# Masked residual kernel on one core: mask loaded by batch in 8 KB rows, converted in place, weights selected once, last group in K slices

### What is the reference?

```python
# x (32, 32, 512) f32, coeff (32,) f32, cond (32,) i32 in 0..15, mask (32, 512, 512) i32 in {0, 1},
# W (512, 512), b (512,), weights (16, 32, 32) f32
def L0(h, W, b, coeff, mask):
    output = einsum('bsi,oi->bso', h, W) + b
    sign = (2 * mask - 1).astype(float32)
    diff = einsum('bsi,bio->bso', h, sign)
    return output + diff * coeff[:, None, None]

def L1(x, weights, condition):
    return einsum('bct,bcd->bdt', x, weights[condition])

x = x + L0(x, W, b, coeff, mask)
x = x + L1(x, weights, cond)
```

### What does the change do?

The mask is loaded one batch at a time. The 512 input channels are split as 4p+t, so that partition p holds channels 4p to 4p+3 and one row of a load is 8 KB, contiguous in HBM; W and x are transposed with the same split. The buffer holds four groups (16 loads), the conversion writes its floats over the integers, and a slot is free again when the products of its group are done. The sign product has a PSUM bank of its own, and the coefficient is applied when that bank is added. x stays in SBUF for all groups and takes bias, linear, sign and second product in place, and the output is stored from it. The weights of all groups are selected in one series of matmuls at the start, in one matrix `bd` for each group. The small inputs are loaded as single rows and spread by a matmul. The last group is loaded in slices of the contraction (two slots of t, then one, then the last in two column halves). The loops are unrolled, and stores go out on the queue of the loads. In the diff, removed lines are mostly left out, since they stand above.

```diff
...
+    RING = 4
+    HALF = D // 2
...
-    mask_v = mask.rearrange("(g b) (t p) o -> g t p b o", b=BG, p=P)
+    mask_v = mask.rearrange("n (p t) o -> n p t o", t=T)
+    tail_v = mask[BG * LAST:BG * G, :, :].rearrange("b (p t) o -> p b t o", t=T)
...
+        raw = sb("raw", [P, RING * BG, T, D], I32)
+        xs = sb("xs", [P, G, D])
...
+        sel = sb("sel", [P, J, BG, G, C])
+        bd = sb("bd", [P, G, P])
...
+        lin = [pb("lin0", [P, D]), pb("lin1", [P, D])]
+        sg = [pb("sg0", [P, D]), pb("sg1", [P, D])]
+        mix = [pb("mix0", [P, D]), pb("mix1", [P, D])]
...
+        def signs(first, n, t0, t1, lo, hi):
+            return raw[:, first:first + n, t0:t1, lo:hi].bitcast(F32)
...
-            for n, (lo, w) in enumerate(PIECES):
+            load_x(0)
+            load_mask(0, 0)
+            load_mask(0, 1)
+            load_x(1)
+            load_mask(0, 2)
+            load_mask(0, 3)
+            for g in range(1, RING):
+                load_x(g + 1)
+                for b in range(BG):
+                    load_mask(g, b)
+            for g in range(RING, LAST):
+                load_x(g + 1)
+                if g > RING:
+                    store(g - RING - 1)
+                sp.wait_ge(sg_done, g - RING + 1)
+                for b in range(BG):
+                    load_mask(g, b)
+            store(LAST - RING - 1)
+            sp.wait_ge(sg_done, LAST - RING + 1)
+            k = slot(LAST, 0)
+            for n in range(2):
+                sp.dma_start(raw[:, k + 2 * n:k + 2 * n + 2, 0:2, :], tail_v[:, 2 * n:2 * n + 2, 0:2, :])\
+                  .then_inc(tail01_landed[n], 16)
+            sp.dma_start(raw[:, k:k + BG, 2, :], tail_v[:, :, 2, :]).then_inc(tail2_landed, 16)
+            for n in range(2):
+                sp.dma_start(raw[:, k:k + BG, 3, n * HALF:(n + 1) * HALF], tail_v[:, :, 3, n * HALF:(n + 1) * HALF])\
+                  .then_inc(tail3_landed[n], 16)
+            for g in range(LAST - RING, LAST):
+                store(g)
+            for n in range(2):
                 sp.wait_ge(y_ready, LAST + n + 1)
-                sp.dma_start(out_v[LAST, :, lo:lo + w], y_last[:, lo:lo + w]).then_inc(piece_stored, 16)
-            sp.wait_ge(piece_stored, 16 * len(PIECES))
-            sp.wait_ge(stored[0], 16 * (G // 2 + 1))
-            sp.wait_ge(stored[1], 16 * (G // 2))
+                sp.dma_start(out_v[LAST, :, n * HALF:(n + 1) * HALF], xs[:, LAST, n * HALF:(n + 1) * HALF])\
+                  .then_inc(stored, 16)
+            sp.wait_ge(stored, 16 * (G + 1))
...
+            def select(j):
+                pool.wait_ge(hit_ready, j + 1)
+                nc.gpsimd.tensor_tensor(
+                    sel[:, j, :, :, :],
+                    ident_c[:, :].unsqueeze(1).unsqueeze(1).to_broadcast([P, BG, G, C]),
+                    hit[:, j, :, :].rearrange("p g b -> p b g").unsqueeze(3).to_broadcast([P, BG, G, C]),
+                    ALU.mult).then_inc(sel_ready, 1)
...
+                pool.wait_ge(xT_done, g + 1)
+                nc.gpsimd.tensor_tensor(xs[:, g, :], xs[:, g, :], bias_all[:, :], ALU.add).then_inc(xb_ready, 1)
...
-                    add_bias(h, k)
+            add_bias(0)
+            select(2)
+            select(3)
+            for g in range(1, G):
...
+            act.dma_start(cond_row[:, :], cond.unsqueeze(0)).then_inc(cond_landed, 16)
+            act.dma_start(cc_row[:, 1, :], coeff.unsqueeze(0)).then_inc(coeff_landed, 16)
+            act.dma_start(bias_row[:, :], bias.unsqueeze(0)).then_inc(bias_landed, 16)
+            act.dma_start(cw_in[:, :, :], cw_v).then_inc(cw_landed, 16)
...
+            for g in range(LAST):
+                act.wait_ge(mask_landed[slot(g, 0)], 16 * (g // RING + 1))
+                convert(slot(g, 0), 1, 0, T, 0, D)
+                if g > 0:
+                    copy_xT(g + 1)
+                act.wait_ge(mask_landed[slot(g, 2)], 16 * (g // RING + 1))
+                convert(slot(g, 2), 1, 0, T, 0, D)
+            k = slot(LAST, 0)
+            act.wait_ge(tail01_landed[0], 16)
+            convert(k, 2, 0, 2, 0, D)
+            act.wait_ge(tail2_landed, 16)
+            convert(k, 2, 2, 3, 0, D)
+            for n in range(2):
+                act.wait_ge(tail3_landed[n], 16)
+                convert(k, 1, 3, 4, n * HALF, (n + 1) * HALF)
...
+            nc.vector.tensor_tensor(coeff_hit[:, :, :], lin[1][:, B:2 * B].rearrange("p (g b) -> p g b", b=BG),
+                                    blocks[:, :].unsqueeze(1).to_broadcast([P, G, BG]), ALU.mult)\
...
+            def add_base(g):
+                dve.wait_ge(xb_ready, g + 1)
+                dve.wait_ge(lin_done, g + 1)
+                nc.vector.tensor_tensor(xs[:, g, :], lin[g % 2][:, :], xs[:, g, :], ALU.add).then_inc(base_ready, 1)
+            def add_signed(n, g, bank, lo, hi):
+                dve.wait_ge(sg_done, n + 1)
+                nc.vector.scalar_tensor_tensor(xs[:, g, lo:hi], bank[:, 0:hi - lo], coeff_tok[:, g:g + 1],
+                                               xs[:, g, lo:hi], ALU.mult, ALU.add).then_inc(x1_ready, 1)
+            def add_mix(n, g, bank, lo, hi):
                 dve.wait_ge(mix_done, n + 1)
-                nc.vector.tensor_tensor(half[:, lo:lo + w], mix[:, lo:lo + w], x1[:, lo:lo + w], ALU.add)\
+                nc.vector.tensor_tensor(xs[:, g, lo:hi], bank[:, 0:hi - lo], xs[:, g, lo:hi], ALU.add)\
                     .then_inc(y_ready, 1)
...
+            dve.wait_ge(coeff_step, 2)
+            for g in range(LAST):
+                dve.wait_ge(mask_landed[slot(g, 1)], 16 * (g // RING + 1))
+                convert(slot(g, 1), 1, 0, T, 0, D)
+                if g > 0:
+                    add_mix(g - 1, g - 1, mix[(g - 1) % 2], 0, D)
+                dve.wait_ge(mask_landed[slot(g, 3)], 16 * (g // RING + 1))
+                convert(slot(g, 3), 1, 0, T, 0, D)
+                add_base(g + 1)
+                dve.wait_ge(base_ready, g + 1)
+                add_signed(g, g, sg[g % 2], 0, D)
+            k = slot(LAST, 0)
+            dve.wait_ge(tail01_landed[1], 16)
+            convert(k + 2, 2, 0, 2, 0, D)
+            add_mix(LAST - 1, LAST - 1, mix[(LAST - 1) % 2], 0, D)
+            dve.wait_ge(tail2_landed, 16)
+            convert(k + 2, 2, 2, 3, 0, D)
+            dve.wait_ge(tail3_landed[0], 16)
+            convert(k + 1, 3, 3, 4, 0, HALF)
+            dve.wait_ge(base_ready, G)
+            add_signed(LAST, LAST, sg[LAST % 2], 0, HALF)
+            dve.wait_ge(tail3_landed[1], 16)
+            convert(k + 1, 3, 3, 4, HALF, D)
+            add_mix(LAST, LAST, mix[LAST % 2], 0, HALF)
+            add_signed(LAST + 1, LAST, lin[0], HALF, D)
+            add_mix(LAST + 1, LAST, trp[:, :, :].rearrange("p t c -> p (t c)"), HALF, D)
...
+                pe.wait_ge(x_landed[g], 16)
+                if g > 0:
+                    pe.wait_ge(xT_ready, g)
...
+            def linear(g):
+                pe.wait_ge(xT_ready, g + 1)
+                if g > 1:
+                    pe.wait_ge(base_ready, g - 1)
...
+                    last = nc.tensor.matmul(bank[S * b:S * b + S, 0:hi - lo], xT[:, g % 2, t, S * b:S * b + S],
+                                            signs(slot(g, b), 1, t, t + 1, lo, hi).rearrange("p n t o -> p (n t o)"),
+                                            start=(t == 0), stop=(t == T - 1))
                 if t == T - 1:
-                    last.then_inc(acc_done, 1)
-
-            def second(n, lo, w):
-                pe.wait_ge(x1_ready, n + 3)
-                nc.tensor.matmul(mix[:, lo:lo + w], bd[:, :], x1[:, lo:lo + w], start=True, stop=True)\
+                    last.then_inc(sg_done, 1)
...
+            for j in range(J):
+                pe.wait_ge(sel_ready, j + 1)
+                for b in range(BG):
+                    last = nc.tensor.matmul(misc[C * b:C * b + C, 0:G * C], cwT[:, j, :],
+                                            sel[:, j, b, :, :].rearrange("p g d -> p (g d)"),
+                                            start=(j == 0), stop=(j == J - 1))
+            last.then_inc(wsel_done, 1)
...
+            for g in range(LAST):
+                linear(g + 1)
+                if g > 1:
+                    pe.wait_ge(x1_ready, g - 1)
+                pe.wait_ge(conv_act, 2 * g + 2)
+                pe.wait_ge(conv_dve, 2 * g + 2)
+                for t in range(T):
+                    signed(g, sg[g % 2], t, 0, D)
+                if g + 2 < G:
+                    transpose_x(g + 2)
+                if g == 0:
+                    pe.wait_ge(bd_ready, BG)
+                if g > 1:
+                    pe.wait_ge(y_ready, g - 1)
+                second(g, g, mix[g % 2], 0, D)
...
+            half = [sg[LAST % 2], lin[0]]
+            pe.wait_ge(x1_ready, LAST - 1)
+            pe.wait_ge(base_ready, LAST)
+            for t in range(T - 1):
+                pe.wait_ge(conv_act, 2 * LAST + 1 + t // 2)
+                pe.wait_ge(conv_dve, 2 * LAST + 1 + t // 2)
```

(192 more changed lines are left out.)

154 lines of the change are left out of this document (37 added, 117 removed).

### What does the profiler show before the change?

The page is one execution under the profiler, slowest core; times in us unless marked ns, Lnnn a source line. Parts: engine busy times, 40 slices in busy tenths (PEclk is TensorE's granted clock), DMA queues, the critical chain, the costliest instruction groups (busy, mean ns, idle before and its releaser), DMA issues.

```text
span 112.9 us, 1543 instructions
## 1 busy us (share of the span) xinstructions
PE 92.2 (82%) x534; PEld 40.6 (36%) x534; DVE 43.8 (39%) x73; ACT 38.0 (34%) x31; POOL 23.9 (21%) x22
## 2 busy tenths in 40 slices
PE   0007979935999999999999999999998999975571
PEld 0001954530334343343433244443323366422230
DVE  3004440079100960483078028406541554164531
ACT  0400240099100184039109602850716071334220
POOL 2000520063002700460172037007303400000000
PEclk9999999998599999999999999999999999999985
DMA  2949999999999999999999999999999999999920
GB/s 41 334 129 363 399 389 388 385 388 388 385 387 389 385 388 397 392 390 387 400 388 385 396 393 386 388 401 388 386 393 395 386 374 362 355 288 239 277 98 23
DMA packets 25063, 38.95 MB, mean 345 GB/s; under 512 B 1762, under 2 KB 8290, under 8 KB 25059
## 3 DMA queue, kind: packets, MB, share of 16 engines
q1 hardware_dynamic: 23376, 37.23, 92.6%
q10 hardware_dynamic: 1682, 1.67, 4.2%
HBM read 36.80 MB, written 2.10 MB: 345 GB/s over the span
## 4 chain that ended last, share of the span: by engine, by line
PE 33%; SPq 28%; DMA 25%; DVE 5%; issue 3%; ACT 2%; ACTq 1%; DVEq 0%
DMA raw<-in_mask_Bx4096x_ik_dram 18%; SPq L182 15%; PE acc L414 12%; SPq L139 10%; PE acc L421 8%; DMA coeff_all<-in_condB_coeff_dram 7%; DVE sgn L323 3%; PE mix L429 3%; SPq L136 3%; PE pick L408 3%; PE side L392 2%; PE pick L385 2%; ACT sgn L241 2%; PE trp L400 2%; PE side L421 1%
## 5 line engine op out<-in xcount | busy, mean ns | idle before, releaser
L421 PE MATMUL acc<-sgn,xsT 128*32 128x512 f32 x224 | 29.7, 618 | 3.8 <-ACT sgn L241 2.5
L414 PE MATMUL acc<-wT,xT 128*128 128x512 f32 x56 | 28.3, 652 | 0.8 <-ACT xT L236 0.8
L241 ACT ACTIVATE sgn<-raw 128x2048 f32<-128x2048 int32 x14 | 26.2, 1905 | 6.9 <-DMA raw<-in_mask_Bx4096x_ik_dram 4.9
L205 POOL TENSOR_TENSOR sel<-ident_c,hit 128x512 f32<-128x512 f32 x8 | 8.4, 1048 | 60.3 <-PE pick L408 49.2
L323 DVE TENSOR_SCALAR sgn<-raw 128x2048 f32<-128x2048 int32 x14 | 18.2, 1304 | 5.3 <-DMA raw<-in_mask_Bx4096x_ik_dram 5.3
L236 ACT ACTIVATE xT<-trp 128x512 f32<-128x512 f32 x8 | 4.8, 597 | 41.0 <-PE trp L400 41.0
L334 DVE TENSOR_TENSOR x<-acc,xb 128x512 f32<-128x512 f32 x7 | 4.8, 692 | 35.1 <-PE acc L421 35.1
L414 PEld LDWEIGHTS acc<-wT,xT 128*128 128x128 f32 x56 | 11.1, 210 | 18.4 <-issue 14.2
L215 POOL TENSOR_TENSOR xb<-x_in,bias_all 128x512 f32<-128x512 f32 x8 | 14.9, 1862 | 4.2 <-DVE x L334 4.2
L429 PE MATMUL mix<-x,bd 128*128 128x512 f32 (+2 forms) x20 | 9.9, 577 | 1.0 <-DVE x L334 0.8
L421 PEld LDWEIGHTS acc<-sgn,xsT 128*32 128x32 f32 x224 | 5.0, 109 | 14.7 <-issue 10.2
(11 more groups left out here) (30 smaller groups left out, 29.9 us busy)
## 6 DMA issues: line engine op xcount, KB each, us to landing
raw<-in_mask_Bx4096x_ik_dram SPq DMA_DIRECT2D x28, 1024.0 KB, 14.5
x_in<-in_x_dram SPq DMA_DIRECT2D x8, 256.0 KB, 10.9
raw<-in_mask_Bx4096x_ik_dram SPq DMA_DIRECT2D x4, 512.0 KB, 12.0
raw<-in_mask_Bx4096x_ik_dram SPq DMA_DIRECT2D x8, 256.0 KB, 5.9
out_dram<-y ACTq DMA_DIRECT2D x6, 256.0 KB, 5.7
w_in<-in_L_cond_W_dram SPq DMA_DIRECT2D x1, 1024.0 KB, 5.5
out_dram<-y SPq DMA_DIRECT2D x1, 256.0 KB, 5.5
out_dram<-y_last SPq DMA_DIRECT2D x1, 128.0 KB, 3.8
```

The costliest lines, as they stand in the source:

```text
L205: nc.gpsimd.tensor_tensor(sel[:, :, :].rearrange("p j (b c) -> p j b c", b=BG), ident_c[:, :].unsqueeze(1).unsqueeze(1).to_broadcast([P, J ...
L241: nc.scalar.activation(sgn[:, T * k + t, :, :], raw[:, T * k + t, :, :], ACT.Copy, bias=-1.0, scale=2.0).then_inc(signs_act, 1)
L414: nc.tensor.matmul(bank[:, 0:w], xT[:, k, t, :], wT[:, t, lo:lo + w], start=(t == 0), stop=False)
L421: last = nc.tensor.matmul(bank[S * b:S * b + S, 0:w], xsT[:, k, t, S * b:S * b + S], sgn[:, T * k + t, b, lo:lo + w], start=False, stop=(t ...
```

### How fast was the old version?

| what | value |
|---|---|
| time, median of 3 runs | 114.15 us (113.49 to 114.24) |
| span of the profiled execution | 112.9 us |
| PE busy | 92.2 us (82%) |
| DVE busy | 43.8 us (39%) |
| ACT busy | 38.0 us (34%) |
| POOL busy | 23.9 us (21%) |
| DMA | 38.95 MB, mean 345 GB/s over the span |
| granted TensorE clock, mean | 0.968 |

### What happened to the run time?

New time over old: 0.909, so faster.

| what | before | after |
|---|---|---|
| time, median | 113.82 us (112.81 to 114.24) | 103.12 us (103.07 to 103.39) |
| span of the profiled execution | 112.9 us | 101.3 us |
| time of the profiled execution | not recorded | 103.07 us |
| PE, DVE, ACT busy | 92.2, 43.8, 38.0 us | 81.8, 49.0, 36.6 us |
| DMA packets | 25,063 | 9,675 |

The ratio is 0.909, with a 95% interval from 0.9039 to 0.9141: the kernel is 10.7 us faster.

A forecast was written before the change was run, and what follows sets the result against it. Loads bound the kernel: 37.4 MB at 390 GB/s (95.9 us), about 4 us lost at the start and a 5.7 us chain gave 105.6 span, 106.8 time; faster rows less 3.5, waits perhaps 1 back: 104.3 us, range 100.3 to 108.8.

The forecast's parts named there:

- a fixed share of a packet's time: Mask loads: 1 KB and 512-byte rows ran slower than 2 KB, so 8 KB rows may reach an estimated 405 GB/s.
- the end's short rows: Last group, 100 to 108 us: 1 KB and 512-byte rows at 250 to 260 GB/s against 390, about 2.8 us.
- the dip at the start: Loads from 6 to 9 us ran at 176 GB/s; about 4 us lost at the start, expected to mend in part only.
- The rate: Mask loads: 8 KB rows estimated at 405 GB/s against 390, 3.5 us less.
- new waits: Waits brought by the change: perhaps 1 us lost of the 3.5 us that 8 KB rows gain.
- The sum without the rate: Whole kernel if 8 KB rows move no faster than 390 GB/s: 105.6 us of span, 106.8 us of time.
- The chain behind the last landing: End of kernel: convert, sign product, add, second product, add, store, put at 5.7 us against 5.4 before.
- slow case: Loads below 365 GB/s, or TensorE's waits making 11.6 us a group: time 116 us; chance of slower 0.06.

### Why was the prediction right, and where terms of its sum missed?

**The main cause is the length of the mask's rows.** The kernel went from 113.82 to 103.12 us. With everything of the change kept and only the body's rows cut from 8 KB to 2 KB, the kernel took 109.41 us instead of 103.12, and the middle (30 to 85 us) ran at 389 GB/s instead of 419. That is 6.3 of the 10.7 us. Deeper buffering, one queue and conversion in place didn't raise the rate: the kernel before, without them, moved 390 GB/s with its 2 KB rows. Its DMA engines were already full there (share 1.05). A row of 2, 4 or 8 KB took one of the 16 engines 84, 160 and 313 ns, an estimate (bytes of the row times 16, over 389, 409 and 419 GB/s). The three lie on one line: 8 ns for the row and 38 ns for each KB. The Trainium skill, HBM Reference, Specifications (TRN2), says that a core streaming alone reaches about 425 GB/s and that its 16 DMA engines set this; the 419 GB/s of this kernel's middle agree. The Trainium skill, DMA: Bandwidth & Descriptors, "Why small descriptors are slow (HBM only)", names a fixed cost of about three cycles for each packet, beside one cycle for 32 bytes. By that, 8 KB rows would be 3.5% faster than 2 KB rows, an estimate from the page; the runs show 7.7%, and the measurement decides.

**What the forecast had right.** It said that the loads bound the kernel and not TensorE: right, as a group took TensorE 9.1 us (the forecast said 9.8) and the loads 10.6. It inferred a fixed share of a packet's time from the slower short rows at the end. It named the end's short rows and the dip at the start as the two other gains. With the last group put back into column pieces, whose rows are 1 KB and 512 bytes long, the kernel took 104.74 us, 1.6 more. With the two loads put back that spread the conditions and coefficients over 128 partitions, it took 105.37 us, 2.25 more, and among rows of 2 KB the same two loads cost 1.63 us.

**The rate was under-sized.** The forecast took 405 GB/s for 8 KB rows, worth 3.5 us less 1 us for new waits. The runs show 419 GB/s and 6.3 us. The forecast used the short rows of the kernel before for the direction only. Worked out, they point above 405 but not to one number: 2 KB rows at 390 GB/s and the 1 KB rows at the 356 GB/s of 90 to 100 us (some 2 KB rows among them) give 420 for 8 KB, and with the 337 GB/s of 96 to 100 us they give 442. Nor did the new waits cost anything that can be seen in the rate. TensorE's first product of signs came at 30 us and not at the forecast's 24, since the weights landed only at 15.8 us; in the kernel with 2 KB rows they landed at 10.9 and that product began at 23.91. The rest of the delay was the first product with W behind them: 5.92 us at a granted clock of 0.61, against 3.67 us. The buffer of four groups hid the delay.

**The sum without the rate came out too short.** It said 106.8 us if 8 KB rows moved no faster. The kernel with rows of 2 KB took 109.41 us, 2.6 more. Its profiled execution, of 110.03 us, shows the terms.

- The forecast let 37.4 MB be moved by the last landing and all stores after it. 38.5 MB had been moved by then (379 GB/s over 101.47 us), 3.0 us more at 389 GB/s. About 0.2 MB of this is a slip in the forecast's sum: 38.95 MB less 1.05 MB for four stores and 0.26 MB for the last group's output is 37.6. The rest is stores that moved together with the last rows. In the kernel after, the four stores are issued from 86.2 us on and 38.2 MB had been moved by the last landing. That the stores took time from these rows is inferred from the amounts; it wasn't tried alone.
- The start lost 2.6 us and not the 4 of the forecast, 1.4 us less.
- The chain behind the last landing took 6.7 us, not 5.7. In the kernel after it took 6.15, where the addition for the first half kept VectorE from the last conversion for 0.7 us.
- From the span to the time the forecast added 1.2 us, the difference between the median of the kernel before and a span whose own time isn't recorded. Within one execution it is 1.8 us (101.3 and 103.07 in the kernel after, 108.2 and 110.03 here), 0.6 us more.

Together 3.0 - 1.4 + 1.0 + 0.6 is the 3.2 us between 106.8 and 110.03.

By the medians the sum without the rate was 2.6 us too short and the gain of the rate 3.8 us too small. The two almost cancel, so 104.3 us came close to 103.1 by more luck than the number shows. The forecast's slow case doesn't follow from its own sum either: 37.4 MB at 365 GB/s give 113.4 us, not 116.

**The parts, from the runs.** By the medians, rows of 8 KB gave 6.3 us, small inputs loaded as single rows 1.6 and slices instead of columns at the end 1.6: 9.5 of 10.7 us, if they add up. The remaining 1.2 us weren't isolated. The kernel before took 0.6 to 0.85 us more beside these variants than beside the kernel after; by the ratios to it the three parts are 5.5, 1.7 and 0.4 us. That the first part is by far the largest stands either way; the size of the last doesn't. The start isn't fully settled: with rows of 4 KB and no spread loads, 0.37 MB was missing by 12 us all the same.

### What carries over to other kernels?

When the DMA engines are full (share at 1.0 or above) and the rate is still under what long rows give, look at the length of the rows and not at the order of the loads; the rates of two row lengths give a fixed cost of a row. Between them this held: from 2 and 8 KB rows, about 410 GB/s was expected for 4 KB rows and 409 measured. Beyond them it is rough: from 1 and 2 KB rows, 8 KB rows come out at 420 to 442 GB/s, and 419 was measured. Splitting the contraction so that a partition holds neighbouring channels makes a row as long as the split allows, and here a buffer of four groups hid that TensorE started late. At the end, cut the last tile along the contraction, so that the products run while the rest lands: loaded whole, the last group cost 5.1 us more in the best of four executions, and in narrow columns 1.6 us more by the medians.

### What did the runs show of the hardware that was not expected?

- Two loads of 16 KB in packets of 128 bytes, spread from one row to 128 partitions, left the DMA engines partly idle while 1 MB loads were queued: share 0.71 from 6 to 9 us among rows of 8 KB, 0.62 among rows of 2 KB. They cost 0.42 and 0.72 MB of loading by 12 us. What left the engines idle isn't shown.
- The weights, 512 packets of 128 bytes on ScalarE's queue, took the longer to land the longer the rows on the other queue were: 9.0 us beside rows of 2 KB, 12.4 beside 4 KB and 14.0 beside 8 KB (13.5 and 13.7 in two other kernels with 8 KB rows). With the two spread loads ahead of them it was 10.8 us beside 2 KB and 16.9 beside 8 KB. The Trainium skill, DMA: Bandwidth & Descriptors, Queues, rings and completion order, says that an engine takes turns between its queues packet by packet; a small packet then waits behind a long one, and the three latencies go that way.
- After 4.74 us without work TensorE ran its next products at a granted clock of 0.50 (1.2 GHz), and 32 matmuls of 256 columns took 3.64 us.
